# Four more tables looked up by one-hot matmuls in the last unit of a recommendation tower, in place of gathers

**Trace summary.** The page is one execution under the profiler, slowest core; times in us unless marked ns, Lnnn a source line. Parts: engine busy times, 40 slices in busy tenths (PEclk is TensorE's granted clock), DMA queues, the critical chain, the costliest instruction groups (busy, mean ns, idle before and its releaser), DMA issues. The chain is left out here.

```text
span 374.3 us, 10396 instructions
## 1 busy us (share of the span) xinstructions
PE 342.1 (91%) x4184; PEld 322.4 (86%) x4184; DVE 231.3 (62%) x680; ACT 179.6 (48%) x355; POOL 264.8 (71%) x282
## 2 busy tenths in 40 slices
PE   1977899899999999999999999999998999279886
PEld 1866799799999999999999999999998999269786
DVE  4899999999448862798349944884387821011000
ACT  2474545265544655374536464564536353344422
POOL 6777777777777777777777777777777777777110
PEclk9999999999999999999999999999999999669899
DMA  7998836264634445353535363446345332544130
GB/s 197 264 235 219 276 92 159 57 143 120 150 97 99 131 100 147 69 161 73 142 88 122 104 154 93 98 131 138 108 87 143 72 91 52 126 136 89 44 50 13
DMA packets 67974, 45.55 MB, mean 122 GB/s; under 512 B 52546, under 2 KB 58393, under 8 KB 67927
## 3 DMA queue, kind: packets, MB, share of 16 engines
q1 hardware_dynamic: 58276, 26.80, 29.7%
q0 software_dynamic: 8800, 17.95, 19.0%
q10 hardware_dynamic: 850, 0.15, 0.2%
HBM read 38.88 MB, written 5.98 MB: 120 GB/s over the span
## 5 line engine op out<-in xcount | busy, mean ns | idle before, releaser
L455 POOL DMA_INDIRECT rows<-table_in,ids_all x272 | 262.4, 965 | 84.0 <-issue 82.0
L721 DVE TENSOR_SCALAR one_hot<-ids_spread,row_number 125x256 fp32r<-125x256 int32 x624 | 194.1, 385 | 33.1 <-PE acc L798 27.9
L797 PE MATMUL acc<-one_hot,table_hi 125*128 125x256 f32 x624 | 161.1, 298 | 15.5 <-DVE one_hot L721 15.4
L798 PE MATMUL acc<-one_hot,table_lo 125*128 125x256 f32 x624 | 152.1, 281 | 0.0
L797 PEld LDWEIGHTS acc<-one_hot,table_hi 125*128 125x128 f32 x624 | 119.4, 191 | 22.0 <-issue 8.8
L798 PEld LDWEIGHTS acc<-one_hot,table_lo 125*128 125x128 f32 x624 | 119.9, 192 | 0.0
L610 ACT COPY E<-acc 128x128 f32<-128x128 f32 x144 | 46.2, 431 | 95.6 <-PE acc L798 95.6
L624 ACT COPY E<-turned 128x512 f32<-128x512 f32 (+1 forms) x80 | 83.0, 1057 | 3.2 <-PE turned L811 3.2
L752 DVE COPY prods<-dots 128x432 f32<-128x432 f32 x32 | 19.4, 606 | 72.4 <-PE dots L831 65.8
L831 PEld LDWEIGHTS dots<-E 128*54 128x54 f32 x2048 | 55.3, 133 | 6.6 <-issue 2.7
L831 PE MATMUL dots<-E 128*54 128x54 f32 x2048 | 59.3, 217 | 1.2 <-ACT E L624 0.8
(11 more groups left out here) (40 smaller groups left out, 141.5 us busy)
## 6 DMA issues: line engine op xcount, KB each, us to landing
ids_spread<-one_hot_ids_in SPq DMA_DIRECT2D x24, 384.0 KB
products_scratch<-prods SPq DMA_DIRECT2D x62, 91.1 KB
rows<-table_in,ids_all POOLq DMA_INDIRECT x272
E<-table_in SPq DMA_DIRECT2D x5, 448.0 KB
pairs_t<-products_scratch SPq DMA_DIRECT2D x14, 117.0 KB
late_stages<-table_in SPq DMA_DIRECT2D x2, 560.0 KB
rows<-dense_in SPq DMA_DIRECT2D x8, 128.0 KB, 3.4
pairs_t<-products_scratch SPq DMA_DIRECT2D x7, 104.0 KB
```

The source lines that it names most:

```text
L455: pool.indirect_dma_start(out=rows[:, j, n, :], out_offset=None, in_=tables[f], in_offset=bass.IndirectOffsetOnAxis(ap=ids_all[:, col : co ...
L721: nc.vector.tensor_scalar(one_hot[:r, i % ONE_HOT_RING, :], ids_spread[:r, n % ID_BUFFERS, k % PER_ID_GROUP, :], row_number[:r, kind, c : ...
L797: nc.tensor.matmul(bank[:, :UNIT], table_hi[:r, c0 + c, :], hot, start=(c == 0), stop=False)
L798: nc.tensor.matmul(bank[:, :UNIT], table_lo[:r, c0 + c, :], hot, start=False, stop=(c == chunks_of[k] - 1)).then_inc(one_hot_used, 1)
```

**Timings so far.**

| what | value |
| --- | --- |
| time, median of 3 runs | 377.18 us (375.79 to 379.26) |
| the profiled execution's own time | 376.1 us |
| its span | 374.3 us, granted TensorE clock 0.977 on average |
| TensorE (PE) busy | 342.1 us, 91% |
| GpSimd (POOL) busy | 264.8 us; 272 gathers of 965 ns, 82.0 us of "issue" between them |
| VectorE (DVE) busy | 231.3 us; 624 one-hot blocks, 194.1 us |
| ScalarE (ACT) busy | 179.6 us |
| DMA | 45.55 MB, mean 122 GB/s |
| one-hot matmuls of the last table looked up for unit 7 | 20 of them start from 311.96 to 314.23 us |
| tile 13's products: copy to prods, store | copy at 316.37 us, stores issued from 317.04 us |

**Computes.**

```python
e = jnp.stack([tbl_0[ids[:, 0]], ..., tbl_25[ids[:, 25]]], axis=1)
combined = jnp.concatenate([dense[:, None, :], e], axis=1)          # 27 x 128 a sample
interactions = jnp.einsum('bnd,bmd->bnm', combined, combined)
z = jnp.concatenate([dense, interactions[:, TRIU_I, TRIU_J]], axis=1)
h = jnp.concatenate([z, dense], axis=1)
h = jnp.maximum(h @ W_top1 + b_top1, 0.0)     # 607 -> 512
h = jnp.maximum(h @ W_top2 + b_top2, 0.0)     # 512 -> 256
y = h @ W_top3                                # 256 -> 1
```

**Modification.** Tables 12, 16, 18 and 19 (1,250 rows each) are gathered in units 0 to 6 as before, but not in the last unit. There the first five tables' high parts (40 blocks of 128 floats on each partition) are overwritten: once unit 7's look ups of them are done, the four tables are loaded there, ScalarE writes their high parts over the old low parts, VectorE subtracts in place, and four look ups of ten blocks each are placed between the turns of tile 14. Each tile of the last unit has 13 gathers and four turns in place of 17 and five. The hidden chunk 0 of unit 6 now stands before the fourth look up, and VectorE's split of unit 6's products just before that look up's work.

```diff
-ONE_HOT = [1, 10, 13, 14, 15, 22, 0, 2, 7]
-GATHERED = [f for f in range(FEATURES) if f not in ONE_HOT]
+
+ALWAYS = [1, 10, 13, 14, 15, 22, 0, 2, 7]
+LATE = [12, 16, 18, 19]
+ONE_HOT = ALWAYS + LATE
+GATHERED = [f for f in range(FEATURES) if f not in ONE_HOT] + LATE
 ONE_HOT_TABLES = len(ONE_HOT)
-
-
-ORDER = [0] + [f + 1 for f in GATHERED] + [f + 1 for f in ONE_HOT]
+TABLES = len(ALWAYS)
+
+
+ORDER = [0] + [f + 1 for f in GATHERED] + [f + 1 for f in ALWAYS]
 TRANSPOSED = 1 + len(GATHERED)
 PER_BANK = 4
 BANKFULS = -(-TRANSPOSED // PER_BANK)
+TRANSPOSED_LAST = TRANSPOSED - len(LATE)
+BANKFULS_LAST = -(-TRANSPOSED_LAST // PER_BANK)
 
 
 ID_GROUPS = 3
 ID_BUFFERS = 2
...
+LATE_ID_GROUPS = -(-len(LATE) // PER_ID_GROUP)
...
-        for g in range(BANKFULS):
+        for g in range(BANKFULS_LAST):
             yield "turn", u, j, g
-            if g >= BANKFULS - 2:
-                yield "hidden", u - 1, g - (BANKFULS - 2)
+            if g == BANKFULS_LAST - 1:
+                yield "hidden", u - 1, 0
+            yield "look up", u, TABLES + g
+        yield "hidden", u - 1, 1
         yield from tile_dots(u, j, ("hidden", u - 1, 2))
     else:
-        for g in range(BANKFULS):
-            if g < 3:
+        for g in range(BANKFULS_LAST):
+            if g < BANKFULS_LAST - 1:
                 yield "hidden", u - 1, g + 3
-            elif g == 3:
+            else:
                 yield "scores", u - 1
             yield "turn", u, j, g
         yield from tile_dots(u, j)
@@ -224,6 +233,7 @@
...
-    total_chunks = sum(chunks_of)
-    first_chunk = [sum(chunks_of[:k]) for k in range(ONE_HOT_TABLES)]
+    total_chunks = sum(chunks_of[:TABLES])
+    first_chunk = [sum(chunks_of[:k]) for k in range(TABLES)] + [
+        sum(chunks_of[TABLES:k]) for k in range(TABLES, ONE_HOT_TABLES)
+    ]
+    late_chunks = sum(chunks_of[TABLES:])
+
+    room = {
+        k: min(x for x in range(TABLES) if first_chunk[x] + chunks_of[x] >= first_chunk[k] + chunks_of[k])
+        for k in range(TABLES, ONE_HOT_TABLES)
+    }
...
-    made_for = [
-        first_hot[u, k] + chunks_of[k]
+
+    id_groups = [
+        (u, range(first, min(first + PER_ID_GROUP, TABLES)))
         for u in range(UNITS)
-        for k in [min((i + 1) * PER_ID_GROUP, ONE_HOT_TABLES) - 1 for i in range(ID_GROUPS)]
+        for first in range(0, TABLES, PER_ID_GROUP)
+    ] + [
+        (LAST, range(first, min(first + PER_ID_GROUP, ONE_HOT_TABLES)))
+        for first in range(TABLES, ONE_HOT_TABLES, PER_ID_GROUP)
     ]
+    id_group_of = {(u, k): n for n, (u, ks) in enumerate(id_groups) for k in ks}
+    made_for = [first_hot[u, ks[-1]] + chunks_of[ks[-1]] for u, ks in id_groups]
     read_for = {
-        u: max(ACC_USE["look up", u, k] for k in range(ONE_HOT_TABLES)) + 1 for u in range(UNITS)
+        u: max(ACC_USE["look up", u, k] for k in range(ONE_HOT_TABLES) if (u, k) in LOOKUPS) + 1
+        for u in range(UNITS)
     }
...
+        with nc.sbuf_tensor("late_tables", [P, late_chunks, DIM], F32) as late_tables:
+            pass
+        first_hi = sb("first_hi", [P, late_chunks, DIM], F32R)
+        table_hi = sb("table_hi", [P, total_chunks - late_chunks, DIM], F32R)
         table_lo = sb("table_lo", [P, total_chunks, DIM], F32R)
...
+        def table_at(k):
+
+            at = slice(first_chunk[k], first_chunk[k] + chunks_of[k])
+            if at.start >= late_chunks:
+                rest = slice(at.start - late_chunks, at.stop - late_chunks)
+                return table_hi[: rows_of[k], rest, :], table_lo[: rows_of[k], at, :]
+            hi, lo = (first_hi, table_lo) if k < TABLES else (table_lo, first_hi)
+            return hi[: rows_of[k], at, :], lo[: rows_of[k], at, :]
+
+        def arrived(k):
+
+            if k >= TABLES:
+                return late_tables[: rows_of[k], first_chunk[k] : first_chunk[k] + chunks_of[k], :]
+            whole = staging[k % len(staging)][: rows_of[k], : chunks_of[k] * DIM]
...
             def load_table(k):
 
-                if k >= TABLES_IN_FLIGHT:
+                if k < TABLES and k >= TABLES_IN_FLIGHT:
                     sp.wait_ge(table_landed[k - TABLES_IN_FLIGHT], TABLE_PARTS * 16)
-                if k >= len(staging):
+                if k < TABLES and k >= len(staging):
                     sp.wait_ge(lo_done, k - len(staging) + 1)
-                r, c = rows_of[k], chunks_of[k]
-
-                even = r // DMA_ENGINES * DMA_ENGINES
-                src = tables[ONE_HOT[k]].rearrange("(r c) d -> r (c d)", c=c)
-                for part in (slice(0, even), slice(even, r)):
-                    sp.dma_start(
-                        staging[k % len(staging)][part, : c * DIM], src[part, :]
-                    ).then_inc(table_landed[k], 16)
+                if k >= TABLES:
+                    sp.wait_ge(one_hot_used, first_hot[LAST, room[k]] + chunks_of[room[k]])
+
+                even = rows_of[k] // DMA_ENGINES * DMA_ENGINES
+                src = tables[ONE_HOT[k]].rearrange("(r c) d -> r c d", c=chunks_of[k])
+                for part in (slice(0, even), slice(even, rows_of[k])):
+                    sp.dma_start(arrived(k)[part, :, :], src[part, :, :]).then_inc(table_landed[k], 16)
 
...
+                else:
+                    for k in range(TABLES, ONE_HOT_TABLES):
+                        load_table(k)
+                    for n in range(LATE_ID_GROUPS):
+                        load_ids(UNITS * ID_GROUPS + n)
...
-                r, c, c0 = rows_of[k], chunks_of[k], first_chunk[k]
-                nc.scalar.copy(
-                    table_hi[:r, c0 : c0 + c, :],
-                    staging[k % len(staging)][:r, : c * DIM].rearrange("p (c d) -> p c d", d=DIM),
-                ).then_inc(hi_done, 1)
+                nc.scalar.copy(table_at(k)[0], arrived(k)).then_inc(hi_done, 1)
...
+                slot = TRANSPOSED + k if k < TABLES else 1 + GATHERED.index(ONE_HOT[k])
...
+                if u == LAST:
+                    for k in range(TABLES, ONE_HOT_TABLES):
+                        split_table(k)
...
-                            if (u, j, x[2]) == (LAST, 0, BANKFULS - 2):
+                            if (u, j, x[2]) == (LAST, 0, BANKFULS_LAST - 1):
...
-                nc.vector.tensor_tensor(
-                    table_lo[:r, c0 : c0 + c, :],
-                    staging[k % len(staging)][:r, : c * DIM].rearrange("p (c d) -> p c d", d=DIM),
-                    table_hi[:r, c0 : c0 + c, :].bitcast(F32), ALU.subtract,
-                ).then_inc(lo_done, 1)
+                hi, lo = table_at(k)
+                nc.vector.tensor_tensor(lo, arrived(k), hi.bitcast(F32), ALU.subtract).then_inc(lo_done, 1)
...
-                        if kind == "look up" and tuple(x) not in NEXT_LOOKUP.values():
-                            one_hots(*x)
+                        if kind == "look up":
+                            if x[1] >= TABLES:
+                                split_table(x[1])
+                            if tuple(x) not in NEXT_LOOKUP.values():
+                                one_hots(*x)
+                        elif kind == "hidden" and x == [LAST - 1, 0]:
+                            split_pairs(LAST - 1)
                         elif kind == "dots":
-                            if x == [LAST, 0, 0]:
-                                split_pairs(u - 1)
...
-                r, c0 = rows_of[k], first_chunk[k]
+                hi, lo = table_at(k)
+                if k >= TABLES:
+                    pe.wait_ge(lo_done, k + 1)
                 for c in range(chunks_of[k]):
                     i = first_hot[u, k] + c
                     pe.wait_ge(one_hot_ready, i + 1)
-                    hot = one_hot[:r, i % ONE_HOT_RING, :]
-                    nc.tensor.matmul(bank[:, :UNIT], table_hi[:r, c0 + c, :], hot, start=(c == 0), stop=False)
+                    hot = one_hot[: rows_of[k], i % ONE_HOT_RING, :]
+                    nc.tensor.matmul(bank[:, :UNIT], hi[:, c, :], hot, start=(c == 0), stop=False)
                     nc.tensor.matmul(
-                        bank[:, :UNIT], table_lo[:r, c0 + c, :], hot, start=False, stop=(c == chunks_of[k] - 1)
+                        bank[:, :UNIT], lo[:, c, :], hot, start=False, stop=(c == chunks_of[k] - 1)
                     ).then_inc(one_hot_used, 1)
 
...
```

More of the change, by code:

```diff
@@ L34 @@
 BANKFULS = -(-TRANSPOSED // PER_BANK)
+TRANSPOSED_LAST = TRANSPOSED - len(LATE)
+BANKFULS_LAST = -(-TRANSPOSED_LAST // PER_BANK)
 ID_GROUPS = 3
 ID_BUFFERS = 2
-PER_ID_GROUP = -(-ONE_HOT_TABLES // ID_GROUPS)
+PER_ID_GROUP = -(-TABLES // ID_GROUPS)
+LATE_ID_GROUPS = -(-len(LATE) // PER_ID_GROUP)
 PAIRED = 2
@@ L124, in prologue_steps @@
     turns = {1: (0, 0), 3: (0, 1), 4: (0, 2), 6: (0, 3), 7: (0, 4), 8: (1, 0)}
-    for k in range(ONE_HOT_TABLES):
+    for k in range(TABLES):
         yield "look up", 0, k
@@ L141, in first_unit_steps @@
         yield from tile_dots(0, j, ("look up", 1, 5))
-        for k in range(6, ONE_HOT_TABLES):
```

(76 more changed lines are left out.)

**Predicted.** VectorE's serial work and the wait for tile 13's products were to bound the last unit in place of the gathers: +2.5 to +3 us less 1.5, about +1.3 us, giving 378.5 us, with 8 in 10 for 374 to 382 us.

**Effect.** Slower: a run takes 2.0% more time than it did.

The changed kernel takes 383.53 us (median of 5 runs, 382.77 to 386.29) against 377.48 us (375.79 to 379.26): the ratio is 1.020, 95% interval 1.0162 to 1.0239. The ratio and its interval are those on record for all runs together, and not the quotient of the two medians, which is 1.016. The change makes the kernel slower by 1.6 to 2.4%; the prediction was 378.5 us with 374 to 382 us. In what follows two runs lie more than 1.5% above the fastest of their kernel and count as slow: 386.96 us with the loads alone and 380.35 us with eight gathers less; without them the medians of these two kernels are 380.75 and 374.60 us. The profiled execution is the slowest of the five (386.29 us, span 384.4 us), the one of before took 376.1 us (span 374.3 us), so the two traces stand 10.1 us apart where the medians stand 6.05 us apart.

The account below looks back on a forecast made before the run.

Parts of the forecast that it names:

- what the loads collide with: Last unit's ids queue behind 2.56 MB of tables, land near 316 us; tile 13's store slips 2 to 3 us.
- that TensorE has slack: Between 324 and 334 us TensorE was busy 5.46 us of 10, leaving room for 80 added matmuls, about 9 us.
- that the split of tile 13's products waits for the products: In the last unit VectorE waits for tile 13's products, split at about 332 us instead of 329.49 us.
- That the gathers would stop setting the end: In the last unit, eight fewer gathers save about 10 us of GpSimd, so gathers no longer set the end.
- The serial work of the last unit: VectorE's added work, about 18 us for four tables, puts tile 14's dots at about 339 us, tile 15's near 353.
- a steadier clock: In the last tile's dots, 4.99 us at a lowered clock before, it takes off about 1.5 us.
- The way to the other side: Ids and tables early, VectorE ahead, TensorE alone bounds the last unit: last dots 345 us, kernel about 371 us.

**Why the prediction was wrong.**

Tiles 12 and 13 are the unit before the last, tiles 14 and 15 the last; a tile's dots are its dot products on TensorE, and a turn is the transpose of gathered rows ahead of them.

**The main cause of the measured outcome is the transfer of the four tables.** Their 2.56 MB fill the DMA engines from 300 to about 316 us, while tile 13's gathers are still under way in them. With the whole change but for the loads the kernel took 378.28 us, 1.0070 of before (1.0054 to 1.0087), where the whole change is at 1.0200 (1.0162 to 1.0239), so some 1.3 of the 2.0% come with the loads; with the loads alone added to the old kernel it took 383.34 us, 1.0203 of before (1.0122 to 1.0284). The path is in the traces: the gathers moved 0.10 MB in the 4 us from 304 us instead of 0.20 MB, one of them landed 7.76 us after its start, TensorE stood 3.75 us, then worked at a granted clock of 0.50 from 308 to 312 us (the lower level, 1.2 GHz) where it had 1.00 before, and tile 13's dots started at 315.48 us instead of 310.22 us. The Trainium skill, TensorE: Matmul & The Clock Gate, section "What's actually happening", says that the clock has just these two states and falls after idleness; the trace agrees, 0.50 after the stop and 1.00 when work was dense again. How much of the time goes by this one gather isn't measured: no run took away its delay and nothing else.

**The step that failed** is the one on what the loads collide with. The prediction saw that they fill the queue and priced it only for the ids that stand behind them (the store of tile 13 later by 2 to 3 us); the gathers entered it as a rate to subtract, about 50 GB/s (in none of the rows it names; 64 KB each 1.25 us make about 52), not as something that could itself be slowed. Measured, the store of tile 13 was issued at 322.30 us instead of 317.04 us, 5.3 us, and by the gather. The ids' own wait was hidden behind it. It came to light in another execution, of the kernel with the fourth look up placed ahead of the products: there the ids landed 16.4 us after the first table load was issued (the predicted 316 us is 16.5 us after that load's issue at 299.46 us in the changed kernel), VectorE waited 2.18 us for them, and the store followed the second half of the dots 1.7 us later than in the changed kernel (4.25 against 2.60 us), somewhat under the 2 to 3 us predicted. With the table loads paced, which puts the ids' issue off by 14 us, it waited 9.77 us and the kernel took 387.36 us.

**A second step failed: that TensorE has slack, and that the split of tile 13's products waits for the products.** In the changed kernel's trace the late look ups on TensorE, the first of them at the lowered clock, set the pace from 325.6 to 336.2 us. ScalarE copies the third of them before it splits the products, which by estimate had been there for some 2.7 us, so that VectorE's split came at 337.89 us where about 332 us was predicted, and tile 14's dots at 346.22 us where 339 us was. This is from the slowest of five executions, 2.8 us above the median.

**That the gathers would stop setting the end: right.** The last one starts at 337.79 us instead of 346.83 us. The prediction also held that little follows from it, and with nothing but the eight gathers removed the kernel took 374.77 us, 0.9976 of before (0.9949 to 1.0002): tile 14's dots stayed at 334.98 us, since they hang on the products of tile 13, which come back through DRAM. With the other work left in its order that is about all that the idea could bring here, 0.9 us, at most 0.5%, for about 10 us of GpSimd time.

**The serial work of the last unit: right in its numbers by the kernel without loads, and in part by luck.** The prediction had tile 14's dots at about 339 us, tile 15's near 353 us and 1.5 us back from a steadier clock in the last dots. With the loads taken out they were at 339.04 us and 353.10 us, and the last dots took 3.59 us instead of 4.99 us. But the split of the products, predicted for about 332 us and measured at 331.71 us, was late by ScalarE's copy of the third look up and not by a late store (317.48 us instead of 317.04 us). And the gain in the last dots doesn't hang on the gathers: they took 3.59 us with the loads alone added and all gathers kept, and 4.99 or 5.00 us in three kernels whose gathers end 7 to 10 us earlier (the fourth look up placed first, the loads paced, half of the loads). The kernel without loads took 378.28 us; 378.5 us had been predicted, for the kernel with its loads (the kernel before was 375.71 us in that session, so the cost was 2.6 us and not 1.3 us).

**Whether the parts add isn't settled.** The loads alone cost 1.2 to 2.8%, the rest alone 0.5 to 0.9%, both together 1.6 to 2.4%. With the loads alone TensorE waited 8.72 us for the late products; in the changed kernel the look ups fill a part of that time. The look up that follows the products on VectorE (1.49 us and ten blocks, with TensorE at a granted clock of 0.65 from 340 to 344 us) is a part that isn't hidden; placed before them, the kernel took 381.36 us, ratio 1.0151 (1.0111 to 1.0191), a gain over the change that its interval doesn't prove, and in the profiled execution the stop for the gather was shorter too (2.03 us).

**The way to the other side** that the prediction named, TensorE alone bounding the unit with 371 us, needed tables and ids to come for nothing. Even without any table load, ScalarE's copy of the third look up ahead of the split, and VectorE's work for the fourth behind it, put tile 14's dots at 339.04 us.

**Left open:** whether the gathers are slowed by what stands in the queue ahead of them or only by the engines being shared. That a gather waits for all of the loads is out: it landed at 308.64 us, while the loads went on to about 316 us. Pacing helped the gather but lowered the load rate too, and half the volume left its delay as it was (8.55 us), but hardly changed what had been issued when that gather started; both readings fit.

**What to carry to other kernels.**

A load that is on no critical path is not free if it runs beside small transfers that are: look up the DMA share of that stretch, and ask of each gather that is under way there how much slack its reader has, before counting what the load saves. When an engine splits data that has long been there, look at what its program puts ahead of the split: here ScalarE's copy of a look up held the products back. Before taking work from the engine that seems to pace the end, find the second chain: here ten us of gathers were worth 0.9 us, since a round trip of products through DRAM stood right behind. When a queue is slowed or its order changed, follow everything that is issued after it, the small transfers too.

**What was not expected of the hardware.**

- One gather of 128 rows, which without loads kept pace with an issue each 1.25 us, took 7.76 us to land with 2.56 MB of loads queued and 8.55 us with 1.28 MB: in these traces the delay goes by the few us around the gather and not by the total.
- The stop of 3.75 us cost TensorE more than its own time: the turn behind it came 2.7 us late, and since the turn took 1.11 us instead of 0.60 us and eight matmuls 3.41 us instead of 1.91 us at a granted clock of 0.50, tile 13's dots came 5.3 us late.
- The last dots, the same 128 matmuls, took 3.59 us in four of the eight traces and 4.99 or 5.00 us in the other four, without a pattern that the changes explain.
- The spread of the times isn't explained: 380.23 to 386.96 us over four runs with the loads alone, 372.58 to 380.35 us over ten with fewer gathers and nothing else, but 377.24 to 378.53 us over four with the change and no loads.
